# Routed feed-forward tiles as two halves of 256 rows with an expert each, and a down-projection in plain float32

**Trace summary.** How to read it: one execution, slowest core, us unless ns; L and a number is a source line. 1 busy time by engine, 2 the same in 40 slices (tenths; PEclk the granted TensorE clock), 3 DMA queues, 4 the chain that set the end, 5 groups by cost and what they waited for, 6 DMA issues and landing times.

```text
span 753.0 us, 11776 instructions
## 1 busy us (share of the span) xinstructions
PE 675.7 (90%) x3529; PEld 555.8 (74%) x3529; DVE 610.4 (81%) x1275; ACT 401.7 (53%) x694; POOL 351.6 (47%) x336
## 2 busy tenths in 40 slices
PE   2899999999999999999988698997889976887986
PEld 2678788788788788788767587986777765876764
DVE  4578887987987988978887598899957797896986
ACT  2246347347247356356346567774633375763865
POOL 2112233166366366366378045007107777751770
PEclk9999999999999999999999799999999999998999
DMA  9314613114115115114324454435731265452122
GB/s 304 118 57 132 216 45 140 57 49 173 60 50 188 44 50 192 43 50 142 95 68 115 148 177 145 127 112 162 224 123 50 77 187 157 136 151 92 48 79 63
DMA packets 55163, 87.36 MB, mean 116 GB/s; under 512 B 8752, under 2 KB 30398, under 8 KB 55102
## 3 DMA queue, kind: packets, MB, share of 16 engines
q1 hardware_dynamic: 44496, 70.28, 28.6%
q0 software_dynamic: 7168, 14.69, 6.8%
q10 hardware_dynamic: 3438, 1.65, 0.8%
HBM read 59.33 MB, written 27.26 MB: 115 GB/s over the span
## 4 chain that ended last, share of the span: by engine, by line
PE 50%; DVE 18%; POOL 13%; issue 9%; DMA 4%; ACT 4%; DVEq 1%; ACTq 1%; SPq 0%; POOLq 0%
PE banks L1276 19%; PE banks L1269 14%; POOL got L598 8%; PE banks L1375 3%; PE banks L1401 3%; PE banks L1233 3%; POOL sorted_x L579 3%; PE banks L1448 2%; PE banks L1438 2%; DVE yo L1091 2%; DVE hN_lo L1111 1%; PE banks L1362 1%; DMA sorted_x<-xr,rows_now 1%; PE banks L1252 1%; DVE hT_lo L1111 1%
## 5 line engine op out<-in xcount | busy, mean ns | idle before, releaser
L579 POOL DMA_INDIRECT sorted_x<-xr,rows_now x112 | 120.6, 1077 | 93.9 <-DVEq L906 61.7
L598 POOL DMA_INDIRECT got<-sorted_y,y_rows x112 | 117.3, 1047 | 86.8 <-DMA sorted_y<-yo 51.3
L1269 PE MATMUL banks<-A,hN_hi 128*128 128x512 f32 x384 | 153.7, 400 | 1.6 <-DVE A L826 1.3
L1269 PE MATMUL banks<-A,hN_lo 128*128 128x512 f32 x384 | 150.5, 392 | 0.0
L566 POOL TENSOR_TENSOR zh<-zt,hT 128x512 f32<-128x512 f32 x42 | 55.5, 1322 | 169.5 <-ACT zt L711 169.5
L697 ACT ACTIVATE ag_hi<-banks 128x512 fp32r<-128x512 f32 x48 | 28.6, 595 | 118.3 <-PE banks L1269 118.3
L1269 PEld LDWEIGHTS banks<-A,hN_hi 128*128 128x128 f32 x384 | 72.4, 189 | 19.3 <-DVE hN_lo L968 3.0
L1269 PEld LDWEIGHTS banks<-A,hN_lo 128*128 128x128 f32 x384 | 72.4, 189 | 14.4
L1375 PE MATMUL banks<-ag_hi,A 128*128 128x512 f32 x168 | 68.0, 446 | 0.4 <-DVE A L1104 0.4
L1015 DVE TENSOR_TENSOR ag_lo<-banks,ag_hi 128x512 fp32r<-128x512 f32 x48 | 32.6, 688 | 41.5 <-ACT ag_hi L697 40.8
L1276 PE MATMUL banks<-hT_hi,wh_hi 128*128 128x512 f32 x144 | 60.1, 417 | 6.8 <-DVE hT_lo L832 2.3
(11 more groups left out here) (199 smaller groups left out, 1724.3 us busy)
## 6 DMA issues: line engine op xcount, KB each, us to landing
stage<-in_adj_dram SPq DMA_DIRECT2D x64, 512.0 KB, 4.4
xg<-sorted_x SPq DMA_DIRECT2D x42, 256.0 KB
sorted_y<-yo SPq DMA_DIRECT2D x42, 256.0 KB
sorted_x<-zeros SPq DMA_DIRECT2D x18, 256.0 KB
out_dram<-x SPq DMA_DIRECT2D x7, 512.0 KB, 3.9
sorted_x<-xr,rows_now POOLq DMA_INDIRECT x112
got<-sorted_y,y_rows POOLq DMA_INDIRECT x112
x<-in_x_dram ACTq DMA_DIRECT2D x2, 512.0 KB, 7.5
```

What stands on the lines that cost most here:

```text
L579: nc.gpsimd.indirect_dma_start(out=sorted_x[round_of(b)], out_offset=bass.IndirectOffsetOnAxis(ap=rows_now[:, t, k:k + 1].bitcast(U32), ax ...
L598: nc.gpsimd.indirect_dma_start(out=got[:, q % 2, t, j, :], out_offset=None, in_=sorted_y[r], in_offset=bass.IndirectOffsetOnAxis(ap=y_rows ...
L1269: ins = nc.tensor.matmul(AG[c], h[:, t, :], A[b % 2 if b < LAST else 0][:, t, CH * c:CH * c + CH], start=(t == 0 and h is hidden(l, hN_hi) ...
```

**Timings so far.**

- time, median of 3: 753.83 us (753.67 to 757.5)
- the profiled execution: 754.74 us, span in the profile 753.0 us
- PE busy: 675.7 us (90%)
- DVE busy: 610.4 us (81%)
- ACT busy: 401.7 us (53%)
- POOL busy: 351.6 us (47%)
- chain that ended last: PE 50%, DVE 18%, POOL 13%, issue 9%, DMA 4%, ACT 4%

**Task.**

```python
h = _layernorm(x)
for i in range(3):
    m = h @ weight[i]
    aggr = A @ m                                   # A: 1024 x 1024 per graph, 0 or 1
    h = gru_cell(aggr, h, w_ih, w_hh, b_ih, b_hh)
x = x + h
xn = _layernorm(x)
_, idx = top_k(xn @ Wg + bg, 2)                    # 2 experts of 8 for each node
mask = one_hot(idx, 8).sum(-2)
h = gelu(einsum('td,edh->teh', xn, W1) + b1)       # 128 -> 256, erf form
y = einsum('teh,ehd->ted', h, W2) + b2             # 256 -> 128
out = x + einsum('ted,te->td', y, mask)
```

**Change tried.** Each tile keeps 512 rows, but as two parts of 256 rows, each with its own expert. The regions are padded to multiples of 256 rows, so the tiles number 24 and 12. The up-projection takes 12 matmuls of 256 columns in place of 6 of 512, with two sets of W1 copied per tile and four Gelu calls of 256 columns. The down-projection takes Gelu's output and W2 unsplit in plain float32: 8 matmuls of 128 columns into one result bank, in place of 16 of 256 into two; ScalarE's high parts and VectorE's low parts of g go away, and the bias is added in one pass. The transposes get a second bank. W2's split, which the dense units still need, moves to two later steps. Graph 7's adjacency is converted in steps 5 to 11 and 14. The sums of graphs 4 to 6 move from VectorE to GpSimd, after its gathers; those of graphs 2 and 3 stand at steps 3 and 8 of round 1.

```diff
-TILES = [n * N * TOP // CH + E - 1 for n in ROUND_GRAPHS]
+TILES = [(n * N * TOP // SUB + E - 1 + PARTS - 1) // PARTS for n in ROUND_GRAPHS]
...
-        XT, U, TRF = bank(0), [bank(1), bank(4)], bank(7)
+        XT, U, TRF = [bank(0), bank(3)], [bank(1), bank(4)], bank(7)
-        Y = [psum[:, 5:7, :], psum[:, 2:4, :]]
+        Y = [bank(5).rearrange("p (t d) -> p t d", t=CT), bank(2).rearrange("p (t d) -> p t d", t=CT)]
...
-        SUMS_AT = {0: ('G', 1), 1: ('G', 2), 2: ('F', 29), 3: ('F', 34), 4: ('F', 39), 5: ('D', 8), 6: ('D', 14)}
-        CONVERT_AT = (21, 22, 23, 24)
+        SUMS_AT = {0: ("G", 1), 1: ("G", 2), 2: ("F", FIRST_TILE[1] + 3), 3: ("F", FIRST_TILE[1] + 8),
+                   4: ("P", 0), 5: ("P", 1), 6: ("P", 2)}
+        CONVERT_AT = (5, 6, 7, 8, 9, 10, 11, 14)
+        SPLIT_AT = (17, FIRST_TILE[1] + 4)
...
# gpsimd, at its end
-            for q in range(4, LAST):
-                gather(q, 0, T)
+            gather(4, 0, T)
+            total(4)
+            gather(5, 0, T)
+            gather(6, 0, T)
+            total(5)
+            total(6)
...
# scalar, step
+                    need(act, down, m - 1)
                     for c in range(HC):
                         act.wait_ge(u_full, 2 * m + c + 1)
-                        nc.scalar.activation(g[p][c], U[c], ACT.Gelu, bias=bias[:, 0, c:c + 1]).then_inc(g_made, 1)
-                    for c in range(HC):
-                        act.wait_ge(g_made, 2 * m + c + 1)
-                        nc.scalar.activation(g_hi[p][c], g[p][c], ACT.Copy).then_inc(g_his[c], 1)
+                        for h in range(PARTS):
+                            ins = nc.scalar.activation(g[p][c][:, part(h, SUB)], U[c][:, part(h, SUB)], ACT.Gelu, bias=bias[h][:, 0, c:c + 1])
+                        ins.then_inc(g_made, 1)
...
# vector, step
-                    nc.vector.tensor_tensor(yo[p][:, :, :], y[:, :, 1, :], b2_all[:, bass.ds(expert[m], 1), :].to_broadcast([P, CT, P]),
-                                            ALU.add).then_inc(y_biased, 1)
-                    dve.wait_ge(y_biased, m + 1)
-                    nc.vector.tensor_tensor(yo[p][:, :, :], y[:, :, 0, :], yo[p][:, :, :], ALU.add).then_inc(yo_made, 1)
+                    for h in range(PARTS):
+                        ins = nc.vector.tensor_tensor(yo[p][:, part(h, ST), :], y_bank(s, m)[:, part(h, ST), :],
+                                                      b2_all[:, bass.ds(expert[m][h], 1), :].to_broadcast([P, ST, P]), ALU.add)
+                    ins.then_inc(yo_made, 1)
...
-                    nc.vector.tensor_copy(w1[k], f32(w1_all[:, bass.ds(e, 1), :].rearrange("p o c -> p (o c)"))).then_inc(w1_set, 1)
-                m = n + 1
-                if there(s, m):
-                    p = m % 2
-                    for c in range(HC):
-                        dve.wait_ge(g_his[c], m + 1)
-                        need(dve, down, m - 1)
-                        nc.vector.tensor_tensor(g_lo[p][c], g[p][c], f32(g_hi[p][c]), ALU.subtract).then_inc(g_los, 1)
+                    for h in range(PARTS):
+                        e = expert[m][h]
+                        ins = nc.vector.tensor_copy(w1[k][:, h, :], f32(w1_all[:, bass.ds(e, 1), :].rearrange("p o c -> p (o c)")))
+                    ins.then_inc(w1_set, 1)
...
# tensor, step
-                    need(pe, x_lo, m)
+                    need(pe, x_lo, m - 1)
...
                     for c in range(HC):
                         need(pe, g_made, 2 * m + c - 1)
-                        hi, lo = w1[p][:, P * c:P * c + P], w1[p][:, HC * P + P * c:HC * P + P * c + P]
-                        for j, (w, v) in enumerate(((hi, xT_hi), (hi, xT_lo), (lo, xT_hi))):
-                            ins = nc.tensor.matmul(U[c], w, v[turned_at(s, m)][:, :], start=(j == 0), stop=(j == 2))
+                        for h in range(PARTS):
+                            hi, lo = w1[p][:, h, P * c:P * c + P], w1[p][:, h, HC * P + P * c:HC * P + P * c + P]
+                            for i3, (w, v) in enumerate(((hi, xT_hi), (hi, xT_lo), (lo, xT_hi))):
+                                ins = nc.tensor.matmul(U[c][:, part(h, SUB)], w, v[j][:, part(h, SUB)], start=(i3 == 0), stop=(i3 == 2))
...
                     for t in range(CT):
-                        rows = slice(P * t, P * t + P)
                         for c in range(HC):
-                            for gh in (g_hi, g_lo):
-                                ins = nc.tensor.matmul(y[:, t, :], gh[k][c][:, rows],
-                                                       w2_all[:, bass.ds(e, 1), c, :, :].rearrange("p o s d -> p (o s d)"),
-                                                       start=(c == 0 and gh is g_hi), stop=(c == HC - 1 and gh is g_lo))
+                            ins = nc.tensor.matmul(y_bank(s, m)[:, t, :], g[k][c][:, P * t:P * t + P],
+                                                   w2_all[:, bass.ds(e[t // ST], 1), c, :].rearrange("p o d -> p (o d)"),
+                                                   start=(c == 0), stop=(c == HC - 1))
```

More of the change, by code:

```diff
@@ L27 @@
 WW = 2 * HC * P
+SUB = 256
+PARTS = CH // SUB
+ST = SUB // P
 ROUND_GRAPHS = (5, 2)
@@ L38 @@
 SPARE = E * REG
-RS = SPARE + CH
+RS = SPARE + SUB
 LAST = B - 1
@@ L149, in gnn_ffn @@
         slots = sb("slots", [P, B * T * TOP], I32)
-        y_rows = sb("y_rows", [P, B * T * TOP], I32)
+        y_rows = slots
         zeros = sb("zeros", [P, 1, P])
@@ L206, in gnn_ffn @@
         counts = sb("counts", [P, B, E])
-        KT = max(ROUND_GRAPHS) * N // CH
-        MOST = max(TILES)
+        KT = max(ROUND_GRAPHS) * N // SUB
+        MOST = max(TILES) * PARTS
         W = T * TOP
         unused = sb("unused", [P, ROUNDS, E])
-        tab_e = sb("tab_e", [P, M], I32)
-        tab_x = sb("tab_x", [P, M], I32)
+        tab_e = sb("tab_e", [P, M * PARTS], I32)
+        tab_x = sb("tab_x", [P, M * PARTS], I32)
         tab_pad = sb("tab_pad", [P, ROUNDS * E], I32)
@@ L226, in gnn_ffn @@
         w1_all = A[1][:, 0:4, :].rearrange("p t n -> p (t n)").rearrange("p (e w) -> p e w", e=E)
[L227 to L230, removed]
+        w1_raw = mem.over("w1_raw", [P, E, HC * P], F32, "stage")[:, :, :]
+        w2_all = mem.over("w2_all", [P, E, HC, P], F32, "A1", 4 * K)
         got = mem.over("got", [P, 2, T, TOP, P], F32, "stage")
         b2_all = mem.over("b2_all", [P, E, P], F32, "xn")
-        w1 = [A[0][:, 4, WW * i:WW * i + WW] for i in range(2)]
-        g = [[rt[c][:, :] for c in range(HC)], [mem.over(f"g1{c}", [P, CH], F32, "A0", 6 * K + c * K // 2)[:, :] for c in range(HC)]]
-        xg = [mem.over(f"xg{i}", [P, CT, P], F32, "A0", 7 * K + i * K // 2) for i in range(2)]
+        w1 = [hN_hi[1][:, :, :].rearrange("p (h t) d -> p h (t d)", h=2), hN_lo[1][:, :, :].rearrange("p (h t) d -> p h (t d)", h=2)]
+        g = [[rt[c][:, :] for c in range(HC)], [mem.over(f"g1{c}", [P, CH], F32, "hT_hi1", c * K // 2)[:, :] for c in range(HC)]]
+        xg = [mem.over(f"xg{i}", [P, CT, P], F32, "hT_lo1", i * K // 2) for i in range(2)]
         xg.append(mem.over("xg2", [P, CT, P], F32, "zt1"))
@@ L238, in gnn_ffn @@
         xT_hi, xT_lo = ag_hi, ag_lo
-        g_hi = [[hT_hi[1][:, c, :] for c in range(HC)], [hN_hi[1][:, CT * c:CT * c + CT, :].rearrange("p t d -> p (t d)") for c in range(HC)]]
-        g_lo = [[hT_lo[1][:, c, :] for c in range(HC)], [hN_lo[1][:, CT * c:CT * c + CT, :].rearrange("p t d -> p (t d)") for c in range(HC)]]
+        row_in = mem.over("row_in", [P, max(ROUND_GRAPHS) * W], F32, "zt0")
+        row_gone = mem.over("row_gone", [P, max(ROUND_GRAPHS) * W], F32, "zt0", max(ROUND_GRAPHS) * W * 4)
+        row_less = mem.over("row_less", [P, max(ROUND_GRAPHS) * W, E - 1], BF16, "beats")
         xd_hi, xd_lo = hT_hi[0], hT_lo[0]
@@ L247, in gnn_ffn, with __init__, part @@
         selT = mem.over("selT", [E, 2, CH], R32, "hN_lo0")
[L248 to L251, removed]
+        w2_hi = mem.over("w2_hi", [P, E, HC, P], R32, "A1", 6 * K)
+        w2_lo = mem.over("w2_lo", [P, E, HC, P], R32, "A0")
+        gm = [[mem.over(f"gm{i}{c}", [P, CH], F32, "A0", 2 * K + (2 * i + c) * K // 2)[:, :] for c in range(HC)] for i in range(2)]
+        yT = [mem.over(f"yT{i}", [P, CH], F32, "A0", 4 * K + i * K // 2) for i in range(2)]
+        gd = [[rt[c][:, :] for c in range(HC)], [mem.over(f"gd1{c}", [P, CH], F32, "A0", 5 * K + c * K // 2)[:, :] for c in range(HC)]]
+        g_hi = [[hT_hi[1][:, c, :] for c in range(HC)], [hN_hi[1][:, CT * c:CT * c + CT, :].rearrange("p t d -> p (t d)") for c in range(HC)]]
+        g_lo = [[hT_lo[1][:, c, :] for c in range(HC)], [hN_lo[1][:, CT * c:CT * c + CT, :].rearrange("p t d -> p (t d)") for c in range(HC)]]
         class Scratch:
-            def __init__(self, below, at):
+            def __init__(self, below, at=0):
                 self.taken = at
-                def part(name, *shape):
-                    v = mem.over(f"{name}_{below}", [P, *shape], F32, below, self.taken)
-                    size = 4
```

(110 more changed lines are left out.)

46 lines of the change are left out of this document (22 added, 24 removed).

**Forecast.** VectorE was taken as nearly full in round 0, with TensorE setting the pace after the change. Savings of 24 (round 0) + 15 (round 1) + 3 (tail) = 42 us, 40 expected, gave 713 us, range 696 to 731 us.

**Effect.** Run time went down by 4.6%.

The kernel takes 719.42 us (median of 4, 718.07 to 720.78), against 754.78 us for the kernel before on the same chip: ratio 0.954, 95% interval 0.951 to 0.957, or about 35 us less. The profiled execution's span is 716.3 us (753.0 us before).

The account below looks back on a forecast made before the run.

Parts of the forecast that it names:

- VectorE is nearly full, and TensorE should set the pace after: Round 0 tiles: VectorE nearly full; the change takes roughly 1.5 us per tile from it, 1 us from ScalarE; TensorE then sets pace.
- The mean interval of round 0: Time per tile in round 0: estimated at 4.2 us after the change, against 4.8 us before.
- The cost of the plain float32 down-projection: Down-projection per tile: 0.21 to 0.32 us per 128-column matmul, 1.7 to 2.6 us for eight, against 1.90 us before.
- The feared slower case: Down-projection weight loads don't hide: 0.5 us per matmul, 4 us per tile, about 765 us total; any slower outcome had chance 0.04.
- Round 0: 24 us predicted: First down-projection to the gather's start: 24 tiles of 4.2 us plus waits make 106 us, about 24 us less.
- The waits at its end: Round 0: some 5 us of other waits, added to 101 us of tiles.
- Round 1: 15 us predicted: Round 1: graph 3's sum stays 93 us after the gather's start; four tiles instead of eight follow, giving about 15 us.
- The tail: Dense tail of 63 us: loses VectorE's three sums, perhaps 5 us; GpSimd's two sums may end last, so 3 us counted.

**Why the prediction held, and where its terms were off.**

**The main cause is fewer tiles plus less VectorE work per tile.** Cutting the tiles from 27 and 15 to 24 and 12 alone, with the old step, took the kernel from 755.2 to 736.3 us (18.9 us). The new step alone, with the old count, took it to 739.7 us (15.5 us). Both together give the 35 us. Most of the step's part is VectorE's: with two passes of 0.69 us per tile put back, the changed kernel went from 719.4 to 732.8 us, 13.4 of the 16.9 us that the step gives at 24 and 12 tiles. ScalarE's two passes, the bias in one pass and the plain float32 format were not tried one by one; what is left for them and the earlier conversions together is some 3 to 4 us.

**"VectorE is nearly full, and TensorE should set the pace after" was right.** VectorE's busy share of round 0 fell from 91% to 68%, and TensorE's rose from 89% to 95%. It also explains why intervals shrank less than VectorE's work: a quiet step takes 3.7 us in both kernels (transposes, 1.4 us up, 1.8 or 1.9 us down). What the lighter VectorE removes is the long steps, those in which normalisation, gating, tables or adjacency conversions share VectorE with the tile: 10 of 26 intervals were over 5 us before, 5 of 23 are after, and 8 of 23 with the two passes put back. The mean interval of round 0 went from 4.63 to 4.38 us; 4.2 us was predicted. The traces of kernels with the same round 0 give 4.24 to 4.38 us. The largest step left there, 6.2 us, is again VectorE's: it makes round 1's tables from 506.7 to 510.3 us, and TensorE stands for 1.90 us until W1's copy comes.

**The cost of the plain float32 down-projection lay in its bounds.** 1.7 to 2.6 us were given for a tile, around a third of a 384-column matmul's 844 ns (0.28 us) for each of the eight; 1.79 us were measured, 0.1 us less than the split one. The feared slower case, with weight loads that don't hide, didn't happen: weight loads run beside the matmuls at the same spacing of 0.11 to 0.12 us. The time given for that case, 765 us, was also too low by its own terms: 2.1 us more in each of 36 tiles is 76 us over the forecast, and round 0 alone has 50 of them.

**Round 0: 24 us predicted, 25.7 us measured** to the gather's start. The forecast counted from the first down-projection, 130 to 106 us; there the traces have 129.9 and 106.7 us, which is 23.2 us. The other 2.5 us came before it, where the start of round 0 also varies by 2 us between traces of the same code. Some luck is in this: 24 tiles of 4.2 us make 101 us, but between the first and the last of 24 down-projections lie 23 intervals, and 23 of 4.38 us are 100.7 us. The waits at its end were sized well: from the last down-projection to the gather 6.0 us (5 were given), 9.6 us before. The earlier conversions, which take a 4.62 us wait for adjacency rows out of the chain, are worth about 2 us by the medians, and that is not clear of noise: with them put back late, the kernel took 721.6 us.

**Round 1: 15 us predicted, 19.3 us measured.** The argument was that the sum of graph 3 waits for its gather and so keeps its distance of 93 us from the gather's start, and that fewer tiles follow. Before, the chain of waits did run over GpSimd's gathers up to graph 3's rows, which VectorE awaited for 1.10 us. After, the distance is 94.6 us, but VectorE no longer waits there, so its staying is a coincidence. From that sum to the dense units it is 12.3 us, 32.8 us before, which is 20.5 us less and not 15: that term was sized too small. The tie to GpSimd has moved forward: graph 7's scale factors are computed on GpSimd amid graph 3's gathers, 68.5 us after the gather's start (70.5 us before), and ScalarE's normalisation follows them in the chain of the changed kernel:

```profile
603.44 0.95 POOL got L618
...
604.40 1.77 POOL r_rstd L590
...
606.25 0.60 POOL r_shift L592
...
606.88 0.04 ACT xr L687
```

From the gather's start up to there this chain runs over GpSimd's gathers alone. From the scale factors to the dense units it is 38.3 us, 55.7 us before, so 17.4 of the 19.3 us lie behind them.

**The tail is the step that failed.** The forecast was that the dense tail loses perhaps 5 us, that GpSimd's two sums can become the last to end, and that 3 us less remain. It became 8.3 us more. That GpSimd could end last was seen; that its sums would slow the dense chain beside them, and hold back the stores, was put at nothing.
- With 12 tiles, round 1 ends before GpSimd has gathered graph 4. GpSimd stood waiting for 19.6 us there before; now its last gather of graph 4 ends 2.2 us after the dense start, graph 4's sum follows on GpSimd, and the gathers of graphs 5 and 6 start 10.1 us after the dense start, in place of 4.6 us. The two last sums thus fall on the very end of the dense chain. With the new step and the old count, where GpSimd still had its pause, the tail was 67.0 us and not 73.6. The old step with fewer tiles has a long tail too (73.2 us), for another reason: there VectorE waits 2.92 us for graph 4's rows and sums them, ahead of the last tile's bias, and TensorE stands for 6.47 us in front of the dense units.
- GpSimd's sums, which run beside the last unit, stretch VectorE's two last subtracts from 1.37 to 6.35 us, and these are on the critical chain. With the last two sums back on VectorE the two subtracts took 1.37 us again, and the kernel 713.3 us, 6.1 us less, of which the trace shows 3.7 us in the tail. This agrees with the Trainium skill, "SBUF — State Buffer", section "Who interferes with whom": a VectorE instruction with two inputs in SBUF contends with a GpSimd instruction that reads SBUF, and one waits for the other. Here the trace goes further than one instruction: the longer of the two subtracts took 4.67 us, while GpSimd's adds took 1.25 to 1.72 us each.
- Graph 6's store can't be issued before its sum is done, and graph 7's stores stand behind it on the same queue: the end comes 9.5 us after the last add, 3.5 us before. With the last two sums left out the kernel took 710.2 us, the end came 5.3 us after the last add, and the tail was 63.4 us, less than the 65.3 us before. So the two sums are what made the tail longer.

So the total held (713 us predicted, in a range of 696 to 731; 719.4 measured) in part by luck, because the terms' errors met: in spans, the terms gave 42 us and 36.7 were measured, the tail 11.3 us worse, round 0 1.7 us and round 1 4.3 us better.

**What to carry to other kernels.**

Padding is paid in whole tiles: with groups of 256 rows in place of 512, two to a tile, 6 of 42 tiles went away, at the price of a second set of W1 to copy per tile and of 12 matmuls of 256 columns in place of 6 of 512, which take the same 1.4 us. Here two engines were both about 90% busy, and the one that carried the occasional side work was the one to relieve, though its plain steps already fitted. And when a stage is shortened, look at the engine that was idle behind it: GpSimd's 19.6 us of waiting were the slack of the tail; without them the work that was moved onto it ran beside the critical subtracts.

**What the runs showed of the hardware that was not expected.**

- A plain float32 matmul of 128 columns shows as two instructions and takes 0.22 us back to back (1.79 us for eight), so that eight of them cost as much as 16 split ones of 256 columns (1.90 us).
- VectorE's subtract of 128x512 from two SBUF inputs, 0.69 us alone, took 1.76 and 4.67 us while GpSimd added SBUF tiles without a pause; GpSimd's adds took 1.25 to 1.72 us each. The longer one ran from 696.93 to 701.60 us, and three whole adds of GpSimd lie within it. Just after the dense start, beside graph 4's sum, two subtracts took 3.23 us.
- After TensorE had stood for 1.90 us at 511 us, the 16 instructions of a down-projection took 3.03 us in place of 1.79. The mean granted clock of 515 to 520 us was 0.75, so TensorE had 1.2 GHz for a part of it and 2.4 GHz for the rest:

```profile
510.00:515.00 5.00, 3.10 (x24) 2.86 (x23) 4.24 (x15) 1.75 (x4) 3.83 (x4) 0.91 0.43 134
515.00:520.00 5.00, 5.00 (x35) 5.00 (x35) 3.13 (x7) 1.48 (x4) 4.03 (x4) 0.75 0.61 184
```
